# The order of two score tiles, and matmuls of zeros in the waits around x1

### What is the reference?

```python
Q, K, V = x @ W1 + b1, x @ W2 + b2, x @ W3 + b3
attn = softmax(einsum('bse,bte->bst', Q, K) / sqrt(128))
x1 = layernorm(x + einsum('bst,bte->bse', attn, V) @ W4 + b4)

scores = sigmoid(x1 @ gate_w.T)               # routing, 64 experts
group_scores = top_k((scores + gate_bias).reshape(T, 8, 8), 2)[0].sum(-1)
# the 4 best groups; in them the 8 best experts; weights * 2.5 / their sum
y = sum_over_experts(w[e] * ((silu(x1 @ Wg[e]) * (x1 @ Wu[e])) @ Wd[e]))
out = layernorm(x1 + y + (silu(x1 @ Ws_gate) * (x1 @ Ws_up)) @ Ws_down)
```

### Which lines change?

TensorE's order of the score halves becomes tile 0 first half, tile 0 second half, tile 1 first half, tile 1 second half. Besides, it multiplies more zeros: one more 128x512 matmul at the front, two ahead of the transposes of the first half of x1, one ahead of that half's logits, and four ahead of the transposes of the second half. They write PSUM banks that nothing reads at that time.

```diff
             pe.wait_ge(sem["idle_dve"], 1)
-            turn_idle(5, IDLE_BANK)
+            turn_idle(6, IDLE_BANK)
...
             own_scores(0)
+            other_scores(0)
             own_scores(1)
-            other_scores(0)
             other_scores(1)
             scores(2)
...
             mix_two(1)
+            turn_idle(2, GATE[0])
             turn_x1(0)
             project(2)
             project(3)
+            turn_idle(1, GATE[0])
             logits(0)
...
             gate_up(0, 0)
             gate_up(1, 0)
+            turn_idle(4, X1_TURN)
             turn_x1(1)
             gate_up(2, 0)
             logits(1)
```

### What does the profiler show before the change?

The page is one execution under the profiler, slowest core; times in us unless marked ns, Lnnn a source line. Parts: engine busy times, 40 slices in busy tenths (PEclk is TensorE's granted clock), DMA queues, the critical chain, the costliest instruction groups (busy, mean ns, idle before and its releaser), DMA issues.

```text
span 117.7 us, 1700 instructions; the slowest of 8 cores (116.6 to 117.7 us)
## 1 busy us (share of the span) xinstructions
PE 107.8 (92%) x532; PEld 87.4 (74%) x532; DVE 94.2 (80%) x241; ACT 75.2 (64%) x137; POOL 47.9 (41%) x35
## 2 busy tenths in 40 slices
PE   5899999996689998999999999999999999999820
PEld 2697889995587786868888887888887878879410
DVE  1365898865999889499999998999898988878762
ACT  5268499852549983968577766758485753554652
POOL 0045997229970003999982606060605140000000
PEclk9999999999999999999999999999999999999998
DMA  3999999400000000000243440000000000000002
GB/s 84 177 284 312 310 307 326 188 0 3 3 0 0 0 0 0 6 0 0 38 123 120 128 107 27 0 0 0 0 0 0 0 6 0 0 0 0 3 0 92
DMA packets 3177, 7.78 MB, mean 66 GB/s; under 512 B 352, under 2 KB 736, under 8 KB 3168
## 3 DMA queue, kind: packets, MB, share of 16 engines
q1 hardware_dynamic: 3168, 7.67, 22.2%
HBM read 7.41 MB, written 0.26 MB: 65 GB/s over the span
## 4 chain that ended last, share of the span: by engine, by line
PE 71%; DVE 16%; ACT 3%; issue 3%; DMA 3%; POOL 1%; DVEq 0%; ACTq 0%
PE ps L236 18%; PE ps L237 17%; PE ps L238 17%; PE ps L566 6%; PE ps L407 3%; DMA first<-first_in 3%; PE ps L417 2%; PE ps L338 2%; DVE hi L944 1%; DVE x L903 1%; DVE sig L931 1%; POOL rstd L766 1%; ACT L738 1%; ACT hid_hi L609 1%; DVE ps L884 1%
## 5 line engine op out<-in xcount | busy, mean ns | idle before, releaser
L609 ACT ACTIVATE hid_hi<-ps 128x512 fp32r<-128x512 f32 (+2 forms) x36 | 20.8, 585 | 16.9 <-DVE ps L1051 15.7
L762 POOL TENSOR_TENSOR w_lo<-w_raw,shared_room 128x768 fp32r<-128x768 f32 x12 | 22.2, 1850 | 22.3 <-ACT shared_room L609 22.3
L238 PE MATMUL ps<-x1T_hi,w_lo 128*128 128x512 f32 (+1 forms) x70 | 26.3, 376 | 0.0
L1055 DVE TENSOR_TENSOR hid_lo<-ps,hid_hi 128x512 fp32r<-128x512 f32 (+1 forms) x32 | 22.0, 688 | 1.6 <-ACT hid_hi L609 0.6
L1051 DVE TENSOR_TENSOR ps<-gated,ps 128x512 f32<-128x512 f32 x31 | 21.1, 690 | 2.3 <-PE ps L566 2.3
L236 PE MATMUL ps<-x1T_hi,shared_room 128*128 128x512 f32 (+1 forms) x50 | 19.5, 389 | 0.0
L237 PE MATMUL ps<-x1T_lo,shared_room 128*128 128x512 f32 (+1 forms) x50 | 19.4, 387 | 0.0
L1046 DVE TENSOR_TENSOR gated<-act_g,ps 128x512 f32<-128x512 f32 x24 | 16.4, 682 | 2.5 <-PE ps L238 1.6
L696 ACT ACTIVATE act_g<-ps 128x512 f32<-128x512 f32 x24 | 14.2, 597 | 4.8 <-PE ps L238 4.7
L238 PEld LDWEIGHTS ps<-x1T_hi,w_lo 128*128 128x128 f32 x70 | 13.2, 188 | 2.6
L803 POOL TENSOR_TENSOR gated<-gated 128x512 f32<-128x512 f32 x7 | 8.9, 1294 | 11.4 <-DVE w_tok L1000 11.4
(11 more groups left out here) (185 smaller groups left out, 208.9 us busy)
## 6 DMA issues: line engine op xcount, KB each, us to landing
w_raw<-w_pairs SPq DMA_DIRECT2D x16, 384.0 KB, 9.7
x_tok<-x SPq DMA_DIRECT2D x2, 256.0 KB, 4.3
then<-then_in SPq DMA_DIRECT2D x1, 384.0 KB, 6.6
out<-x_tok SPq DMA_DIRECT2D x2, 128.0 KB, 1.7
first<-first_in SPq DMA_DIRECT2D x1, 194.0 KB, 3.1
```

The lines of the kernel that those rows point to most:

```text
L238: return nc.tensor.matmul(to, lhs[1], rhs[0], start=False, stop=stop)
L609: return nc.scalar.activation(to, of, ACT.Copy, **more)
L762: return nc.gpsimd.tensor_tensor(to, a, hi.bitcast(F32), ALU.subtract)
L1055: v.tensor_tensor(hid_lo[units(q), q % HID, :], hidden_of(q), hid_hi[units(q), q % HID, :].bitcast(F32), ALU.subtract).then_inc(sem["hid_l ...
```

### How long did it take before?

| what | value |
|---|---|
| time, median of 3 runs | 121.23 us (120.4 to 121.37) |
| the profiled execution's own time | 119.47 us |
| span of its slowest core (core 2) | 117.7 us (cores: 116.6 to 117.7) |
| busy: TensorE, VectorE, ScalarE, GpSimd | 107.8, 94.2, 75.2, 47.9 us |
| chain that ended last: TensorE, VectorE | 71%, 16% |
| mean granted TensorE clock, cores 0 to 3 | 0.976, 0.989, 0.997, 0.977 |
| mean granted TensorE clock, cores 4 to 7 | 0.978, 0.990, 0.987, 0.986 |
| granted clock from 33 to 36 us, cores 0, 3, 4 | 0.57, 0.50, 0.57 |
| the same, the other five cores | 1.00 |

### What was expected?

The prediction took TensorE to bound the kernel where the change acts. It summed order +0.7, zeros around x1 −0.6 and earlier clock rise −0.6 to −0.5 us, off 121.23: 120.7 us, range 119.0 to 122.4.

### Faster or slower?

The edit saved 0.69% of the run time.

The changed kernel took 119.56 us (median of 20 executions, 119.05 to 120.12); the kernel before, timed again beside it, took 120.55 us (20 executions, 119.51 to 121.37). The ratio is 0.9931, with a 95% interval of 0.9905 to 0.9958. The fastest executions differ by less than half a microsecond, the slowest by 1.25: the change mostly takes away long executions.

A forecast was written before the change was run, and what follows sets the result against it.

The forecast's parts named there:

- the x1 zeros gain 0.6 us: Around x1: zeros in TensorE's waits remove the half clock at 33 to 36 us, so routing weights load 0.6 us earlier.
- the order costs 0.7 us: At the scores: tile 1's first half moves behind the wait for x's low part, pushing back three passes, about 0.7 us.
- a hole of 0.5 us: At the scores on core 2, still at half speed: the new order's wait for x's low part, nearer 0.5 us.
- an earlier rise of the clock gains 0.6 us: At the front: the sixth zero fills the hole before the first weights; late cores' clocks rise earlier, worth 0.6 us.
- The way to the other side: At the scores: the new hole delays a late core's clock rise some 3 us, half lost; zeros buy nothing: 122.8 us.

### Why was the prediction right in its direction and size, and wrong in its terms?

The prediction was 120.7 us off a first median of 121.23, that is −0.5 us; measured were 119.56 against 120.55, a ratio of 0.9931 (0.9905 to 0.9958), or −0.8 us. The change stayed within 1%, which was given a chance of 0.54, and inside the range (119.0 to 122.4). Of the three terms that it summed, two were mis-sized and one was right for a reason that the trace before did not show. That the sum came near is in part luck: the order was put 0.4 us too high and the gain at the front 0.5 us too high, and the two errors largely cancel.

**The main cause.** The zeros around x1 keep TensorE's clock from falling to half, and as far as the runs show that is the main gain. In the executions that the comparisons use, the kernel before had a core under a mean granted clock of 0.97 in 6 of 14 executions on one chip and 13 of 25 on another; with these zeros, in the changed kernel and in two partial versions (the x1 zeros alone, and all zeros in the old order), it was none of 456 cores. Such a core had a span of 118.9 us on both chips, where cores without half clock had 117.1 and 117.3, and it set the time of its execution: 120.74 us against 119.64 on the second chip. With only the x1 zeros added, the mean fell there from 120.21 to 119.72 us, to where the good executions were. The times alone show less: the ratios of the x1 zeros alone are 0.9987 on the first chip and 0.9967 on the second, and both intervals include 1. In the profiles, half clock behind x1 (from 32 to 38 us) stood on 7 of 32 cores without these zeros (the kernel before and three others) and on none of 40 with them. That an emptier stretch brings the half clock was shown from the other side, on a third chip: with 1.8 us of gate products taken from around the second half of x1 and put behind its logits, all eight cores fell to half clock, and the kernel took 126.1 us where the kernel before took 121.41. A part of these 4.7 us is the moved products themselves and, on four cores, a clock of 0.81 elsewhere.

The Trainium skill, "TensorE: Matmul & The Clock Gate", section "What's actually happening", has it that "the default state is throttled, and activity releases the throttle". The trace agrees: clocks of 0.50 came behind the emptiest stretch ahead of the tail and in the tail itself, and filling that stretch with products of zeros was enough to stop the first.

**The step "the x1 zeros gain 0.6 us".** The amount was about right, the way was not. It was read from core 3, which came 0.6 us late to the routing weights after some 3 us at half clock. Cores with such a short stretch (mean clock of 0.97 to 0.98) have spans only 0.15 to 0.3 us longer than the others (117.29 against 117.14 us, 117.52 against 117.25), and that rarely decides which core is last. What costs is a longer stretch, at a mean clock of 0.963. Against 0.976 that is 0.013 of some 118 us, or 1.5 us of full-speed time; such a core is 1.4 us behind one with the short stretch (118.90 − 117.52). The single profile before held no such core, and no later profile did either, but for the kernel with the gate products moved out of the wait. So that its stretch is the same one, only longer, is inferred. The zeros around x1 removed it. And in the kernel with the emptier wait seven cores stood at half clock for 6 to 7 us, where the short stretches lasted 3 to 4; half of 6.5 us is 0.028 of 118 us and half of 3.5 us is 0.015, and the difference, 0.013, is what the clocks of 0.963 and 0.976 differ by. On its core 4 the half clock lasted until past 40 us, and the routing weights were taken up 4.1 us after they were there.

**The step "the order costs 0.7 us".** The piece that now stands behind the wait for the low part of x, the first half of tile 1, is 0.67 us, as predicted, but the sum took it whole. TensorE had waited at the transposes of the probabilities, and 0.24 us came back there; the cores' spans with the new order alone are 0.30 us longer (117.44 against 117.14), and with all zeros and the old order they were 0.29 us shorter than with the change (116.87 against 117.16, timed apart). On core 2, where the prediction saw a hole of 0.5 us, the wait was 0.20 us, and from the first score matmul to the transposes it took 7.20 us against 7.19: on that core, the last of the profile before, the order cost nothing. In no run does the order show a gain in time: the first row maximum waits for the low part of x either way.

**The step "an earlier rise of the clock gains 0.6 us".** The mechanism is there: with six zeros at the front the products of the queries ran at full speed on 29 of 40 cores (5 to 7 of 8 in each profile), with five on 9 of 32 (1, 1, 2 and 5 of 8). With the sixth zero alone the spans of cores without half clock are 0.45 us shorter (117.14 to 116.69). But the time is that of the slowest core, and in every profile with six zeros one to three of the eight cores still had their queries at half speed, and the core that ended last was one of them: executions without a long half-clock stretch took 119.33 us with the sixth zero alone, 119.45 without. For the time this term was 0.1 us, not 0.6. The sixth zero may besides make the long stretch rarer: in versions without the x1 zeros, 5 of 152 cores with six zeros at the front against 30 of 368 with five, on two chips. That would fit the 0.9969 of the change without its x1 zeros on one of them. On a third chip it came to 1.0009, with 41 of 72 such cores against 60 of 112 in the kernel before; stretches at 0.81 lower the mean clocks there too.

**The sum, corrected.** The order +0.3 us at most, the x1 zeros −0.5, the front −0.1 for the last core: −0.3 us, where the changed kernel measured 119.82 against 120.21 us, −0.4, when both were timed again on another chip. In the first comparison, with −0.8, 14 of 20 executions of the kernel before took longer than the slowest of the changed one, and they reached 121.37 us. Their core clocks are not on record, so that these too were long stretches is inferred; how often those come differs from chip to chip, and the gain would with it. The way to the other side that the prediction named, a later first rise because of the new hole in the scores, did not show: with the new order every core at half speed there was at full speed by 10.7 us, where with the old order the latest rose near 11 us. Its 122.8 us does not add up either: 121.23, the order's 0.7 and half of 3 us make 123.4.

### What carries over to other kernels?

Where eight cores run the same program and the slowest counts, look at the spread of the clocks over cores and executions before a single trace: a rare event on one core in eleven can be most of the difference, and the profiled execution may not hold it. Work of no use in a wait of TensorE's costs nothing when it ends before the wait does, and it can keep the clock up; a rearrangement that opens a new wait upstream is a cost to be weighed by itself. A gain on the average core is worth nothing until it reaches the last one.

### What did the runs show that was not expected?

- Half clock came without a long idle time: on core 0 before, TensorE was busy for 4.16 of the 6 us before 33 us, with no wait of more than 1.0 us, and still got 0.57 of its clock from 33 to 36 us. Core 5, with 4.17 busy microseconds in the same stretch and the transposes of the second half 0.01 us apart (31.39 and 31.38 us), kept 1.00. So under the same emptiness one core fell and the other did not.
- More idle time cost more than itself: with the gate products moved out, TensorE waited 1.7 us longer around the second half of x1, and the spans of cores 4 to 7 grew by 3.7 us.
- The first rise of the clock came before 6.1 us on core 3 and near 11 us on core 2 of the one profile before, with the same program and first inputs that arrived within 0.6 us on all cores. The Trainium skill, in the same section of "TensorE: Matmul & The Clock Gate", says that what the chip looks at is "free-running", so that it does not start with the kernel; the trace agrees in that the instant differs from core to core.
